# A two-layer decoder on 8 cores: grouped array tiles with wide drains in the front and in cross attention, and a recurrence solved in two 64x64 blocks

## The chip, the cores and the metric

The kernel runs on all eight cores of one Trainium2 chip. Each core takes one of eight sequences and runs the same program with the same weights; no core talks to another. The metric is the device time of the slowest core in microseconds, as the median of several runs. Below, PE is TensorE, ACT is ScalarE, DVE is VectorE, POOL is GpSimd, and SP is the engine whose queue issues the transfers from HBM.

## What is computed

Per sequence x has 256 tokens of 128 features, and a context has the same shape. Two layers of three parts follow, each part with a residual and a layer normalization:

```
# L0 attention: per token, 64 heads of 64; q and k are clipped at zero
kv  = einsum('bsid,bsjd->bsdj', k, v)
out = einsum('bsid,bsdj->bsij', q, kv) / (q . sum_i k + eps)     # then @ Wo + bo
# L0 cross attention: 16 heads of 8, softmax over 256 context tokens
# L0 feed-forward: 8 experts of 256, the two best of each token
# L1 attention: convolution, then a gated delta rule over the tokens
S = S * exp(g_t);  u = beta_t * (v_t - k_t S);  S = S + k_t u;  o_t = q_t S
# L1 cross attention: elu+1 keys and queries with prefix sums
# L1 feed-forward: 8 experts and 2 shared ones, gated by h1 * h3
```

The 64x64 matrices of the first attention belong to a single token: `sum_d q[i,d] k_sum[d]` scales q, and with q scaled by the key sum the product needs no kv matrix. All arithmetic is in float32. The recurrence is done in two chunks of 128 tokens: within a chunk a unit triangular 128x128 matrix is inverted per head, by doubling the size of the inverted blocks level by level.

## The kernel before

**Strands and order.** Each engine's program is written as generators (strands): F is the front (first attention), X prepares the context, C0 and C1 are cross attention and first experts of token tiles 0 and 1 (128 tokens each), D prepares the recurrence, S0 and S1 are its two chunks, T0 and T1 the rest of layer 1. `ORDER` (line 128) is a hand-over list such as `F:30 X:1 F:5`: every engine goes through the strands in this one order, so a strand's step that waits holds up everything behind it on its engine. Semaphores tie the engines together.

**Front.** `f_uses` (line 78) lists the uses of four PSUM banks `fb`, taken in turn. Per tile t there are 8 key uses, a key sum, 8 query and 8 value uses, 5 groups of products and the output projection. A key, query or value use is four matmuls of 128x128 weights against 128 tokens (line 337). Keys are clipped and added into `kacc` by DVE (433) and folded by a matmul (342). A query use is drained by four DVE operations of 64x256 (446), a value use by four ACT ones (389), since each half of the partitions goes to another place: even tokens lie in the lower half of `q_sb` and `v_sb`, odd ones in the upper half. In a product group PE makes 6 or 7 times two token pairs, four matmuls of 64x64 by 64x66 (356), on the four quarters of the array; the 65th column is the denominator. One bank of a group is scaled by DVE (460), the other is copied by ACT (398), scaled by POOL (494) and moved by ACT (404), back into `q_sb`. The projection is 32 matmuls whose stationary operand is every 32nd element of `q_sb` (367); `x_in` is added and normalized. For tile 0 the keys of tile 1 stand between the product groups, and the queries and values of tile 1 come after the projection of tile 0, mixed with C0.

**Cross attention.** Queries and keys lie in four places of 32 partitions per group of four heads. A step takes two heads: two matmuls of 8 rows against 256 keys (632), DVE's maximum (770), ACT's exponential with the sum (717), four transposes (641), a DVE copy (777), and four matmuls with the values (649). There are 8 such pairs per tile (`PAIRS`), and then a copy (722), transposes (655), the division (783), the output matmul and the normalization. C1 follows C0.

**Recurrence.** `s_dve` masks scores and keys of a head together into `d_MA` (1097). Each of `LEVELS = 7` levels has a mask by POOL into `d_Bm` (1172), four 128x128 matmuls (947), two copies by ACT (1029), eight matmuls (957, 959) and two DVE subtractions of 128x512 (1119). Then one solve (967), a copy, and the output (976).

**Transfers.** SP issues all loads at the start, in this order: x, the small constants' first part, four pieces of 512 KB of key weights, four of 1 MB of query and value weights, the context, more constants, `wo_sb`, the rest of the constants, `f_sb`, `g_sb` (lines 1434 to 1447). Each weight has a place of its own. Tokens are transposed on PE.

## Time and profile before

| | us |
|---|---|
| median of 3 runs | 355.24 |
| lowest and highest run | 351.49, 355.71 |
| span of the profiled execution, slowest core | 349.0 |
| spans of the eight cores in it | 340.3 to 349.0 |

The page gives no time but the span for the profiled execution. A busy row gives the time in which an engine has an instruction running. A float32 matmul has two records in the trace, so 64 records are 32 matmuls of the program; a transpose has one. In the stage table the clock is a share of 2.4 GHz, so 0.50 is 1.2 GHz. PEld is the load of the stationary operand, which runs beside PE.

### The profile page before, as it was taken

How to read it: one execution, taken by the hardware profiler on the slowest of the kernel's cores; microseconds unless marked ns; L12 is line 12 of the kernel's file. 1: busy time of each engine (PE TensorE's matmuls, PEld its weight loads, DVE VectorE, ACT ScalarE, POOL GpSimd, SP SyncE). 2: the span in 40 equal slices, each digit the busy share in tenths (PEclk: the TensorE clock that was granted, in tenths of full speed). 3: DMA queues.
4: the chain of work that ended last, by engine and by line, in shares of the span. 5: the costliest groups of instructions: out<-in, count | busy, mean ns of one | idle time of the engine just before them, and what ended most of it. 6: DMA issues, size and time to landing. Idle time of an engine off the chain costs nothing.

```text
span 349.0 us, 6457 instructions; the slowest of 8 cores (340.3 to 349.0 us)
## 1 busy us (share of the span) xinstructions
PE 271.9 (78%) x2132; PEld 235.4 (67%) x2132; DVE 187.1 (54%) x488; ACT 146.8 (42%) x362; POOL 39.8 (11%) x50
## 2 busy tenths in 40 slices
PE   1977487779898995698999395567899777779592
PEld 0967376479786874598777294336799666669592
DVE  0579647472697568313555324374744644647454
ACT  0059916240495866403433142454122131565551
POOL 0000012000100003101000101013641222001001
PEclk9999969889999997699999769565999995698798
DMA  7999998000000000000000000000000000000000
GB/s 147 317 270 329 313 353 304 25 2 1 0 0 2 0 5 3 0 2 0 0 2 1 3 0 0 0 3 1 0 2 2 1 1 2 0 1 2 0 4 15
DMA packets 3392, 18.42 MB, mean 53 GB/s; under 512 B 288, under 2 KB 1184, under 8 KB 2720
## 3 DMA queue, kind: packets, MB, share of 16 engines
q1 hardware_dynamic: 3360, 18.01, 16.9%
q8 instruction: 18, 0.29, 0.3%
q14 instruction: 14, 0.11, 0.1%
HBM read 17.88 MB, written 0.13 MB: 52 GB/s over the span
## 4 chain that ended last, share of the span: by engine, by line
PE 56%; DVE 14%; ACT 13%; issue 11%; DMA 2%; POOL 2%; DVEq 1%; SPq 0%; POOLq 0%; ACTq 0%
PE front L337 8%; PE front L367 8%; ACT v_sb L389 7%; PE back L1231 3%; PE front L356 3%; PE front L632 2%; PE front L649 2%; DMA wqkv_sb<-in_w_qkv 2%; DVE q_sb L460 2%; PE front L678 2%; PE back L959 1%; PE back L947 1%; PE back L649 1%; PE back L957 1%; PE front L641 1%
## 5 line engine op out<-in xcount | busy, mean ns | idle before, releaser
L337 PE MATMUL front<-x_inT,wqkv_sb 128*128 128x128 f32 x384 | 51.4, 292 | 6.5 <-ACT v_sb L389 4.2
L337 PEld LDWEIGHTS front<-x_inT,wqkv_sb 128*128 128x128 f32 x384 | 48.1, 204 | 9.8 <-issue 9.6
L389 ACT ACTIVATE v_sb<-front 64x256 f32<-64x256 f32 x64 | 41.3, 646 | 21.7 <-PE front L337 20.9
L446 DVE SCALAR_TENSOR_TENSOR q_sb<-front,ksum 64x256 f32<-64x256 f32 x64 | 38.2, 597 | 4.2 <-PE front L337 3.1
L367 PE MATMUL front<-wo_sb,q_sb 128*128 128x128 f32 x128 | 29.1, 392 | 0.0
L367 PEld LDWEIGHTS front<-wo_sb,q_sb 128*128 128x128 f32 x128 | 28.5, 312 | 0.2 <-issue 0.2
L510 POOL TENSOR_TENSOR mv<-mv,mhalf 128x1 f32<-128x1 f32 x12 | 6.6, 548 | 144.6 <-DVE mv L506 144.6
L356 PE MATMUL front<-v_sb,q_sb 64*64 64x66 f32 x512 | 12.7, 254 | 13.3 <-DVE q_sb L460 5.1
L1231 PE MATMUL back<-xT,g_sb 128*128 128x128 f32 x120 | 21.3, 326 | 0.8 <-DVE q_sb L1367 0.6
L356 PEld LDWEIGHTS front<-v_sb,q_sb 64*64 64x64 f32 x512 | 11.1, 163 | 15.3 <-issue 15.2
L1231 PEld LDWEIGHTS back<-xT,g_sb 128*128 128x128 f32 x120 | 18.7, 233 | 2.0 <-issue 1.9
L1172 POOL TENSOR_TENSOR wqkv_sb<-wqkv_sb,small_sb 128x512 f32<-128x512 f32 x14 | 17.9, 1296 | 17.4 <-DVE wqkv_sb L1097 8.0
L494 POOL TENSOR_TENSOR f_h<-f_h,rnorm 128x384 f32<-128x384 f32 (+1 forms) x10 | 8.7, 873 | 74.3 <-DVE rnorm L457 74.3
L404 ACT ACTIVATE q_sb<-f_h 64x192 f32<-64x192 f32 (+1 forms) x40 | 14.9, 371 | 2.1 <-POOL f_h L494 1.6
L460 DVE TENSOR_TENSOR q_sb<-front,rnorm 64x192 f32<-64x192 f32 (+1 forms) x40 | 14.7, 368 | 1.5
L1119 DVE TENSOR_TENSOR wqkv_sb<-wqkv_sb,back 128x512 f32<-128x512 f32 (+1 forms) x12 | 7.7, 644 | 11.6 <-PE back L959 11.6
L1367 DVE SCALAR_TENSOR_TENSOR q_sb<-back,small_sb,q_sb 128x128 f32<-128x128 f32 x30 | 9.1, 345 | 8.2 <-PE back L1231 3.9
L398 ACT ACTIVATE f_h<-front 128x396 f32<-128x396 f32 (+1 forms) x10 | 5.2, 524 | 19.1 <-PE front L356 19.1
L1290 ACT ACTIVATE q_sb<-back,small_sb 128x128 f32<-128x128 f32 x30 | 9.4, 363 | 9.0 <-PE back L1231 8.7
L717 ACT ACTIVATE probs<-front,nmax 128x256 f32<-128x256 f32 x16 | 7.4, 470 | 13.0 <-DVE nmax L770 13.0
L1029 ACT ACTIVATE wqkv_sb<-back 128x256 f32<-128x256 f32 x12 | 4.6, 385 | 17.7 <-PE back L947 17.4
L433 DVE SCALAR_TENSOR_TENSOR kacc<-front,kacc 128x512 f32<-128x512 f32 x14 | 9.7, 691 | 3.1 <-PE front L337 2.4
(341 smaller groups left out, 530.5 us busy)
## 6 DMA issues: line engine op xcount, KB each, us to landing
wqkv_sb<-in_w_qkv SPq DMA_DIRECT2D x4, 1024.0 KB, 16.7
g_sb<-in_g_w SPq DMA_DIRECT2D x1, 3840.0 KB, 45.8
wqkv_sb<-in_w_qkv SPq DMA_DIRECT2D x4, 512.0 KB, 8.1
wo_sb<-in_w_o SPq DMA_DIRECT2D x1, 2048.0 KB, 28.4
f_sb<-in_f_w SPq DMA_DIRECT2D x1, 2048.0 KB, 36.6
small_sb<-in_small SPq DMA_DIRECT2D x1, 1775.0 KB, 32.1
small_sb<-in_small SPq DMA_DIRECT2D x1, 1220.0 KB, 25.4
x_in<-in_x SPq DMA_DIRECT2D x1, 128.0 KB, 2.2
```

The costliest lines, as they stand in the source:

```text
L337: mm = nc.tensor.matmul(bank[:, tile(k)], wqkv_sb[:, w, (4 * m + k) * P:(4 * m + k + 1) * P], x_inT[:, tile(t)], start=True, stop=True)
L356: mm = nc.tensor.matmul(fb[(n - 1 + h) % 4][tok * HALF:(tok + 1) * HALF, k * VW:(k + 1) * VW], q_sb[rows, t2, :], v_sb[rows, t2, :], start ...
L367: mm = nc.tensor.matmul(bank[:, 0:P], o_by_j[:, :, j], wo_sb[:, j, :], start=(j == 0), stop=(j == HA // 2 - 1))
L389: ins = nc.scalar.activation(dst, src, ACT.Copy)
L404: ins = nc.scalar.activation(dst, bank_rows(stage[:, g % 2, :], g_count)[rows, :, cols], ACT.Copy)
L433: ins = nc.vector.scalar_tensor_tensor(acc, bank[:, :], 0.0, acc, ALU.max, ALU.add)
L446: ins = nc.vector.scalar_tensor_tensor(dst, src, 0.0, ks, ALU.max, ALU.mult)
L460: ins = nc.vector.tensor_tensor(dst, src[0][rows, :, cols], rn[rows, 0, :].unsqueeze(2).to_broadcast([HALF, count, 32]), ALU.mult)
L649: mm = nc.tensor.matmul(cb[3][r * 32:(r + 1) * 32, tile(g)], vpad[:, st, g, r, :], probsT[:, i % 2, j, st, :], start=(st == 0), stop=(st = ...
L1172: nc.gpsimd.tensor_tensor(d_Bm[:, t, l % 2], d_MA[:, t, :, 1, :], c("levels")[:, tile(l)].unsqueeze(1).to_broadcast([P, HD, P]), ALU.mult) ...
L1231: mm = nc.tensor.matmul(hidden_bank(t, e, w)[:, tile(kf)], g_sb[:, w, a:a + P], xT[:, tile(t)], start=True, stop=True)
L1290: ins = nc.scalar.activation(h1s[:, t, e % 2, kf, :], hidden_bank(t, e, 0)[:, tile(kf)], ACT.Identity, bias=b1[:, n:n + 1])
```

## The change

Front: `f_uses` treats both tiles at once up to the values. A key use is two matmuls with 256 moving tokens. A query or value use (8 of each, not 16) is 16 matmuls with 64 stationary columns; each pair writes the two halves of the partitions of a pair of banks, so one operation of 128x1024 drains the use. Token halves are blocks of 32 tokens now, not even and odd. A product group is drained whole, in turn by DVE, and by an ACT copy with a POOL scaling, into a separate `o_sb`. The projection is 32 x 4 matmuls on the four quarters of the array, a copy by ACT, and a fold by two matmuls. Cross attention makes the scores of all 16 heads on four row tiles, takes maxima over two banks at a time, adds them (negated) to the query as a ninth row against a key row of ones, makes the scores again in transposed form, exponentiates four times 128x1024, and has the sum as a ninth value column. The recurrence works on two diagonal blocks of 64 with `LEVELS = 6`, and solves the lower half after the upper one. x and the context arrive transposed from the host as well. The output weights are loaded twice (once for each half of the partitions, 4 MB in place of 2) over the used query and value weights, `f_sb` over the key weights, and `g_sb` late, over `v_sb`. `ORDER` is new.

```diff
-LEVELS = 7
+LEVELS = 6
...
+    keys = [("k", m) for m in range(KU)]                      # KU = 16
+    rest = [("v", 0), ("ksum",)] + [use for m in range(HA // 8) for use in (("q", m), ("v", m + 1))][:-1]
+    first, second = products(0), products(1)
+    return keys + rest + first + [("wo", 0), second[0], ("fold", 0)] + second[1:] + [("wo", 1), ("fold", 1)]
...
+                    for k in range(2):
+                        mm = nc.tensor.matmul(fb[m % 4][:, k * S:(k + 1) * S], wqkv_sb[:, 0, (2 * m + k) * P:(2 * m + k + 1) * P],
+                                              x_inT[:, :], start=True, stop=True)
+                elif kind in ("q", "v"):
...
+                    for i in range(8):
+                        for half in range(2):
+                            mm = nc.tensor.matmul(double[half * HALF:(half + 1) * HALF, i // 4, (i % 4) * P:(i % 4 + 1) * P],
+                                                  wqkv_sb[:, w, (8 * m + i) * HA:(8 * m + i + 1) * HA],
+                                                  tokens_by_half[:, :, half, :], start=True, stop=True)
...
+                        for ch, h in ((0, 0), (1, 1), (0, 1), (1, 0)):
+                            u = t * HALF + ch * QUARTER + first + k
+                            rows = slice(h * HALF, (h + 1) * HALF)
+                            mm = nc.tensor.matmul(double[ch * HALF:(ch + 1) * HALF, h, k * VW:(k + 1) * VW],
+                                                  q_sb[rows, u, :], v_sb[rows, u, :], start=True, stop=True)
...
+                        for ch, jh in ((0, 0), (1, 1), (0, 1), (1, 0)):
+                            rows = slice(ch * HALF, (ch + 1) * HALF)
+                            mm = nc.tensor.matmul(double[jh * HALF:(jh + 1) * HALF, ch, 0:D], o_sb[rows, jh * (HA // 2) + j, :],
+                                                  wo_sb[rows, jh * (HA // 2) + j, :], start=(j == 0), stop=(j == HA // 2 - 1))
...
+                    nc.scalar.activation(v_sb[:, :, 8 * m:8 * m + 8], double[:, :, :].rearrange("p b (i u) -> p u (b i)", u=P),
+                                         ACT.Copy).then_inc(sem["front_act_drained"], 1)
...
+                        ins = nc.vector.tensor_tensor(out_place(first, count), src[:, :, :, 0:HA].rearrange("p h n j -> p j h n"),
+                                                      rn.unsqueeze(1).to_broadcast([P, HA, 2, count]), ALU.mult)
...
+                for gg in range(2):
+                    for r in range(RG):
+                        mm = nc.tensor.matmul(cb[r][:, gg * S:(gg + 1) * S], qpad[rows_of(r, DX), t, 2 * half + gg, :],
+                                              kpad[rows_of(r, DX), 2 * half + gg, :], start=True, stop=True)
...
+                    nc.scalar.activation(probsT[:, t, half, banks2].rearrange("p r g n -> p r (g n)"), (back, front)[t][:, banks2, :],
+                                         ACT.Exp).then_inc(tsem["exp_done"][t], 1)
...
+                        for b in range(2):
+                            rhs = d_X[half(b), t, g, 0, h, :] if l else c("ident")[half(b), half(b)]
+                            mm = nc.tensor.matmul(bank[3 * g][half(b), half(h)], d_Bm[half(b), t, l % 2, 2 * g + h, :], rhs,
+                                                  start=True, stop=True)
...
+                    sp.wait_ge(sem["front_filled"], max(uses.index(("q", last)), uses.index(("v", last))) + 1)
+                    for ch in range(2):
+                        sp.dma_start(by_part[ch * HALF:(ch + 1) * HALF, :, k * n:(k + 1) * n, :],
+                                     wo_by_part[:, :, k * n:(k + 1) * n, :]).then_inc(sem[f"wo_loaded{k}"], 16)
```

The new `ORDER` begins `F:33 X:3 F:5 X:1 F:9 C0:1 F:1 C0:1 F:1 C0:1 F:2 C0:1 F:4 C1:2 C0:1 C1:1 C0:2 C1:1 C0:2 C1:1 C0:4`: all keys, queries and values, then three steps of X, the products of tile 0 and its projection; tile 0's turn, query and scores stand between the last products and the projection of tile 1, and from there C0 and C1 go step by step in turn. Its recurrence part has S0 seventeen steps in while S1 has ten, and T1's experts follow those of T0, as before.

## Rows read from the trace of the kernel before

**Rows 1.** The page's chain of work that ended last, by engine.
```profile
PE 56%; DVE 14%; ACT 13%; issue 11%; DMA 2%; POOL 2%; DVEq 1%; SPq 0%; POOLq 0%; ACTq 0%
```

**Rows 2.** Stages: us; busy PE, PEld, DVE, ACT, POOL (instructions); clock; DMA share; GB/s.
```profile
0.00:19.60 19.60, 10.81 (x74) 10.31 (x75) 6.27 (x14) 0.00 (x0) 0.20 (x4) 1.00 0.87 234
19.60:44.40 24.80, 16.15 (x130) 14.83 (x129) 19.45 (x33) 21.95 (x33) 0.72 (x1) 0.97 1.00 310
44.40:74.90 30.50, 23.59 (x348) 19.85 (x349) 17.18 (x47) 12.29 (x32) 4.37 (x5) 0.84 0.55 187
74.90:89.60 14.70, 14.70 (x70) 14.41 (x70) 5.24 (x11) 0.00 (x0) 0.00 (x0) 0.92 0.01 2
89.60:128.40 38.80, 34.93 (x249) 28.54 (x248) 30.80 (x53) 28.87 (x65) 1.00 (x2) 1.00 0.00 1
128.40:145.00 16.60, 9.86 (x281) 8.31 (x281) 11.06 (x37) 10.77 (x28) 4.36 (x5) 0.79 0.01 3
145.00:160.60 15.60, 15.08 (x72) 14.75 (x71) 1.56 (x6) 0.56 (x2) 0.55 (x1) 0.89 0.01 1
160.60:216.90 56.30, 45.46 (x287) 36.38 (x285) 25.92 (x77) 20.22 (x74) 3.34 (x6) 0.91 0.00 1
216.90:239.10 22.20, 13.73 (x40) 7.71 (x40) 12.63 (x35) 10.44 (x20) 3.73 (x4) 0.58 0.01 1
239.10:270.60 31.50, 29.72 (x226) 28.08 (x227) 15.54 (x29) 8.72 (x20) 12.87 (x10) 0.92 0.00 1
270.60:349.00 78.40, 57.83 (x374) 52.24 (x372) 41.47 (x147) 32.96 (x90) 8.60 (x12) 0.83 0.01 3
```

**Rows 3.** Groups of instructions by line and shape: busy us, mean ns, idle.
```profile
L389 ACT ACTIVATE v_sb<-front 64x256 f32<-64x256 f32 x64 | 41.3, 646 | 21.7 <-PE front L337 20.9
...
L446 DVE SCALAR_TENSOR_TENSOR q_sb<-front,ksum 64x256 f32<-64x256 f32 x64 | 38.2, 597 | 4.2 <-PE front L337 3.1
```

**Rows 4.** Single stretches of PE, from timeline and chain: start us, us, what.
```profile
8.44 9.22 PE L337 MATMUL front<-x_inT,wqkv_sb 128*128 128x128 f32 x64 [2.19 <-DMA wqkv_sb<-in_w_qkv]
...
97.89 1.79 PE front L337 x16
...
120.82 2.00 PE front L337 x16
...
55.00 0.93 PE L356 MATMUL front<-v_sb,q_sb 64*64 64x66 f32 x48 [1.08 <-DVE q_sb L460]
...
244.57 0.71 PE L934 MATMUL front<-wqkv_sb 32*128 32x256 f32 x8
```

**Rows 5.** Drain prices by line and shape, columns as in rows 3.
```profile
L1029 ACT ACTIVATE wqkv_sb<-back 128x256 f32<-128x256 f32 x12 | 4.6, 385 | 17.7 <-PE back L947 17.4
...
L722 ACT ACTIVATE attT<-back 128x512 f32<-128x512 f32 x1 | 0.6, 597 | 0.0
...
L1119 DVE TENSOR_TENSOR wqkv_sb<-wqkv_sb,back 128x256 f32<-128x256 f32 x2 | 0.8, 422 | 2.4 <-PE back L959 2.3
...
L1119 DVE TENSOR_TENSOR wqkv_sb<-wqkv_sb,back 128x512 f32<-128x512 f32 x10 | 6.9, 688 | 9.2 <-PE back L959 9.2
...
L494 POOL TENSOR_TENSOR f_h<-f_h,rnorm 128x448 f32<-128x448 f32 x4 | 3.7, 937 | 54.0 <-DVE rnorm L457 54.0
```

**Rows 6.** The chain in order of time, 160.6 to 217: start us, us, what.
```profile
165.39 0.89 PE front L621 x8
...
193.39 0.61 ACT attT L722
...
200.35 0.57 PE front L672 x2
...
216.87 0.99 PE back L893 x2
```

**Rows 7.** Timeline of PE in the triangle's levels of tile 0.
```profile
249.72 1.13 PE L947 MATMUL back<-wqkv_sb 128*128 128x128 f32 x8 [0.70 <-POOL wqkv_sb L1172]
...
253.17 0.68 PE L947 MATMUL back<-wqkv_sb 128*128 128x128 f32 x4
```

More of the change, by code:

```diff
@@ L105, in f_steps @@
     for use in f_uses():
-        if use[0] == "out" and use[2] == 0:
-            continue
         out += [use[0]] * (WO_SLOTS if use[0] == "wo" else 1)
@@ L283, in chained @@
             return chain
-        def by_act(use):
-            return use[0] == "v" or use[0] == "out" and use[2] == 1
         act_drains = [0]
@@ L339, in f_pe @@
                 elif kind == "ksum":
                     pe.wait_ge(sem["front_dve_drained"], dve_drains[n])
-                    for k in range(4):
-                        mm = nc.tensor.matmul(bank[:, 0:P], c("fold"), kacc[:, k, :], start=(k == 0), stop=(k == 3))
+                    pe.wait_ge(sem["first_loaded"], 16)
+                    for k in range(2):
+                        mm = nc.tensor.matmul(double[:, 0, 0:S], c("fold"), kacc[:, k, :], start=(k == 0), stop=(k == 1))
                 elif kind == "out":
-                    _, t, half, first, count = use
```

647 lines of the change are left out of this document (328 added, 319 removed).

## The prediction

> **What bounds the kernel now.** I read the page's chain of waits first, then the busy times by stage, then the rows of the instructions that fill each stage. The chain shows TensorE (PE) with just over half of the span and VectorE (DVE) and ScalarE (ACT) with 14 and 13% [rows 1]. So the kernel has several limits, and each stage has to be priced alone. The stage table cuts the 349.0 us at the points where PE changes its work [rows 2]: head and keys of tile 0 (19.6), queries and values of tile 0 (24.8), its per-token products with the keys of tile 1 (30.5), its output projection (14.7), queries and values of tile 1 mixed with cross attention (38.8), its products (16.6), its output projection (15.6), the rest of cross attention and the first experts (56.3), the recurrence's preparation (22.2), the triangle of tile 0 up to its output (31.5), and the tail (78.4). Three things are to be seen. In 19.6 to 44.4 PE is busy 16.2 us of 24.8 and ACT 22.0: drains bound it, four ACTIVATE of 64x256 at 646 ns per value use and four DVE operations at 597 ns per query use [rows 2, 3]. In the product stages PE is busy 9.9 of 16.6 us and no drain engine more than 11.1: short matmuls wait for drains in small pieces. In the projections PE is busy all 14.7 us for 32 matmuls, 0.46 us each, while a 128x128x128 matmul of the front takes 0.224 to 0.25 us at the full clock (8 in 1.79 and in 2.00 us) [rows 2, 4].
>
> The sum is against the profiled execution: its page gives the span, 349.0 us. The median of the runs shown is 355.24, 6.2 more, which I take as what lies around the span and add at the end.
>
> **Head and keys.** The first projection matmul starts at 8.44, released by the first 512 KB of key weights, and 32 matmuls take 9.22 us, 2.1 more than 32 at 0.224 [rows 4]. After: the transposed input comes by DMA and the first weight piece has 256 KB, so the start moves to about 4.5 us (bounds 3.5 and 8.4). The keys of both tiles are 32 matmuls with 256 moving columns: 32 x 0.448 = 14.3, with the same slow start 16.4. The fold for the key sum, two such matmuls, is 0.9. Stage: 21.8, so +2.2. The DVE additions into kacc (0.69 for 512 columns, by the like operation in [rows 5]) stay hidden behind 0.9 us of matmuls per use. If the weights stall, the 4 us saved at the start cover it.
>
> **Queries and values.** 16 uses, each 8 pairs of matmuls with 64 stationary columns, one pair member per half of the array's columns. No row shows 64-column tiles over all 128 rows side by side. The nearest is the product stage: 24 matmuls (48 records) on four 64x64 tiles, two of them on the same rows, in 0.93 us, or 0.155 us per four, where one alone would stream 66 columns [rows 4]. So I price a pair as one full matmul: 0.25 (lower 0.224, upper 0.50 when the halves run one after the other). 16 x 8 x 0.25 = 32.0. The drains: one ACTIVATE or DVE operation of 1024 elements per use. ACT takes 385 ns for 256 contiguous columns and 597 for 512, so 0.17 fixed and 0.83 ns an element [rows 5]; scattered, 646 ns for 256 is 1.86 ns an element. DVE takes 422 and 688, so 1.04 ns, and scattered about 1.8. A wide drain is then 1.0 to 2.1 us; the new pattern reads PSUM in steps of 512 B and writes runs of 8, so I take the upper end. Values fill one pair of banks while queries use the other: a round is the larger of two fills, 4.0, and fill plus drain, 2.0 + 2.1. The drains hide just barely. Then keys, values and prefix of cross attention stand ahead of the products: about 3.3 us of PE, which covers the last drain. Stage: 35.3 against 24.8 + 38.8 = 63.6, so -28.3. The cross attention that shared the 38.8 is charged below.
>
> **Products.** Per tile five groups. Three are drained by DVE alone: 896 elements at 1.8 ns (lower 1.04) plus the reciprocal's small steps, 2.3 us; two by an ACT copy of 924 (0.94), 0.6 of DVE, and GpSimd, which does 448 elements in 937 ns now [rows 5], so about 1.9 for 896. DVE carries 3 x 2.3 + 2 x 0.6 = 8.1, and with the first fill 8.5 per tile (bounds 6.5 and 11). 17.0 against 30.5 + 16.6 = 47.1: -30.1. About 9 us of this are the keys of tile 1, already charged in the head.
>
> **Output projection.** 32 steps of four 64x64 tiles with 128 moving columns: 0.24 per step (lower 0.224; upper 0.46, today's price, if the slow part is not today's strided weight load), twice 7.7. New: an ACT copy and two fold matmuls, 1.4 each time, and 3.5 us of cross-attention matmuls standing in it. 21.7 against 30.3: -8.6. The weights are now 4 MB in place of 2, loaded over the used query and value weights. At the 310 GB/s of 19.6 to 44.4 [rows 2] the last 1 MB, released when the last query use is filled, needs 3.4 us, with some 2 us to land, and is wanted after the 8.5 us of products plus three quarters of the first projection; this is the cover, and without it the projection waits those 5 us.
>
> **Cross attention and experts.** Today 56.3 us remain after the second projection. After, tile 0 has scores and maxima behind it and the rest of tile 0 interleaves with all of tile 1. For tile 1: normalization, turn and query as now, 160.6 to 165.4 and the query's 0.9 (5.7) [rows 6]; query drain 0.9; first scores 0.7; four DVE maxima over 1024 elements, 0.15 + 1.04 x 1.024 = 1.2 each (5.0); turning and adding the shift 1.9; turned scores 0.5; four exponentials of 1024 at 1.02 (4.1); value matmuls, 8 steps of four column tiles, 2.0; from the copy to the first expert as now, 193.4 to 200.4 (7.0) [rows 6]; about 1.5 for the hand-overs; tile 0 in between, an estimate of 5 (bounds 0 and 10). Then the experts to the next stage, 200.4 to 216.9 as now (16.5) [rows 6]. Sum 50.8: -5.5. The four-way row tiles of the scores are shown: four 32-row matmuls of 256 columns take 0.71 us together, where one after the other they would take 1.8 [rows 4].
>
> **Recurrence.** Preparation is the same, less some 0.7 in the first masks. A level of tile 0 alone lasts 253.17 - 249.72 = 3.45 us [rows 7], and between 239.1 and 270.6 PE is busy 29.7 of 31.5 us: PE bounds it. After, a 128x128x128 matmul becomes two diagonal 64x64 tiles. Such a pair costs between 0.07 (half of the 0.155 of four) and 0.155; I take 0.14, as half the array stands idle. A level is 12 pairs, 1.7 us of PE, where 12 matmuls take 2.7 to 3.0; the chain through ACT (0.28) and DVE (422 ns for 256 columns where 688 now) is about 2.5. Tile 0's five levels beyond the first with tile 1's four beside them: about 15 us of PE, with hand-overs 17. The solve takes three rounds (short matmuls 0.3, DVE 0.4, waits 0.3) and the output 1.5: 4.5. Stage 21.5: -10.0 (bounds -18 and 0). Tail: the same work, with one level less of tile 1 in it: -2.0.
>
> **Sum.** +2.2 - 28.3 - 30.1 - 8.6 - 5.5 - 0.7 - 10.0 - 2.0 = -83.0; span 266.0, and with 6.2 around it 272.2 us.
>
> **Rivals.** *Column halves run one after the other (0.07).* The pair costs 0.50: +32 in queries and values, +6 in the value matmuls of tile 1: 310 us. Against it stand the 0.155 us of four tiles, two of which share rows [rows 4]. For it: there each tile has 64 rows, not 128. The Trainium skill (TensorE: Matmul & The Clock Gate, the mechanism in Part 3) says that a weight load overlaps a running matmul only where their row groups differ; the two halves share all rows, so by that page this rival would be the case, while the row shows tiles on shared rows overlapping.
>
> *Wide drains become the bound (0.10).* At 3.6 ns an element, twice the slowest row, a drain is 3.8 us and a round 5.8 in place of 4.1: 8 x 1.7 = 14, and products 6 x 1.6 = 10: 296 us. The TensorEngine Tiling page of the Trainium skill (PSUM Bottleneck) warns of this: tiling speeds up the matmuls and not the emptying of PSUM.
>
> *Half clock (0.10).* Where PE is sparse the granted clock is low: 0.58 in 216.9 to 239.1, 0.79 in the products [rows 2]. If the tiled recurrence runs at 1.2 GHz its 10 us are gone, and the last scores and projection lose 8: 290 us.
>
> *The stages do not overlap as ordered (0.04).* Tile 0's cross attention holds tile 1's up by 20 us rather than 5: 287.
>
> *Not faster (0.02).* The drain mechanism alone would have to cost 90 us more to end over 362: with 8 rounds, 11 us each, so a drain of 13 us or 13 ns an element, seven times the slowest row.
>
> *Forecast (0.67).* Its own range is 248 to 287: pair at 0.224 (-3), drains at full rate (-8), no hold-up by tile 0 (-5), recurrence at its lower bound (-8); upwards the products at 11, the hold-up at 10 and the recurrence at -5 (+15 in all).
>
> **Numbers.** 272 us. The range of 8 in 10 is 248 to 300: it takes in the forecast, the clock, the order and most of the drain case, and leaves out the serial halves. Faster by over 2% 0.97, within 2% 0.01, slower by over 2% 0.02; 2% is about what a measurement of this kernel can tell from no change.
>
> **What would show it.** 16 query and value uses in about 32 us with PE busy nearly throughout; ACT and DVE groups of 1024 elements at 1.0 to 2.1 us; a projection step of 0.24; the product stages at 8 to 9 us; the last score stage's exponentials near 1.0 us; a level pair of both tiles near 3.4 us. The prediction fails if the pair measures 0.5, if wide drains last over 2.1 us, or if the stretch from the second projection to the preparation is not near 51 us.

## The result and the profile after

| | before | after |
|---|---|---|
| median, us | 355.03 (4 runs) | 289.61 (4 runs, 288.00 to 290.92) |
| ratio, 95% interval | | 0.819 (0.812 to 0.826) |
| span of the profiled execution, slowest core | 349.0 | 286.1 |
| spans of the eight cores | 340.3 to 349.0 | 282.1 to 286.1 |

The changed kernel takes 18% less time. 272 us was forecast with a range of 248 to 300; the time lies inside the range, 17.6 us above the forecast.

The page's chain of work that ended last, by engine and by line:

```profile
PE 61%; DVE 13%; issue 9%; ACT 8%; POOL 5%; DMA 2%; DVEq 1%; POOLq 0%; ACTq 0%
PE front L352 11%; PE front L380 7%; PE front L343 6%; PE back L1257 4%; POOL o_sb L494 3%; PE back L680 2%; PE back L641 2%; DMA x_inT<-in_xT 2%; PE back L698 1%; PE front L623 1%; PE front L369 1%; DVE q_sb L1393 1%; DVE res L887 1%; PE front L680 1%; PE back L651 1%
```

ACT fell from 13 to 8% of it, as its 64x256 drains are gone, and PE holds more of it than in [rows 1]. The stages of the changed kernel, on core 6, columns as in [rows 2]: head and keys; queries and values; context; products of tile 0; its projection; products of tile 1; its projection; cross attention and first experts; preparation; recurrence to tile 0's output; tail.

```profile
0.00:23.50 23.50, 17.88 (x64) 14.82 (x64) 12.39 (x23) 0.00 (x0) 0.20 (x4) 0.93 0.90 247
23.50:58.60 35.10, 34.15 (x518) 33.02 (x517) 10.16 (x11) 9.69 (x9) 0.73 (x1) 0.85 0.86 239
58.60:63.90 5.30, 4.02 (x21) 3.13 (x24) 1.73 (x3) 1.57 (x4) 0.00 (x0) 0.89 0.87 189
63.90:74.40 10.50, 5.21 (x260) 4.58 (x261) 6.37 (x17) 2.29 (x4) 4.89 (x2) 1.00 0.20 42
74.40:83.30 8.90, 8.90 (x271) 8.90 (x274) 3.99 (x8) 0.00 (x0) 0.00 (x0) 0.81 0.02 6
83.30:96.40 13.10, 7.49 (x284) 6.19 (x277) 6.99 (x20) 2.43 (x4) 5.59 (x4) 0.92 0.01 3
96.40:107.90 11.50, 11.34 (x272) 10.58 (x272) 4.22 (x4) 0.03 (x1) 0.28 (x1) 0.74 0.01 4
107.90:168.40 60.50, 46.90 (x466) 39.73 (x466) 23.29 (x74) 21.42 (x54) 3.89 (x7) 0.74 0.18 66
168.40:190.40 22.00, 14.14 (x52) 7.80 (x53) 11.92 (x36) 10.54 (x20) 2.65 (x4) 0.58 0.00 0
190.40:212.20 21.80, 19.44 (x429) 17.46 (x430) 11.60 (x31) 6.03 (x18) 6.43 (x9) 0.91 0.02 4
212.20:286.10 73.90, 52.60 (x391) 46.06 (x389) 37.99 (x146) 32.06 (x88) 6.83 (x11) 0.80 0.01 3
```

| step of the prediction | forecast, us | measured, us |
|---|---|---|
| head and keys (without the key sum) | 20.9 | 23.5 |
| key sum, queries, values, context | 36.2 | 40.4 |
| products, both tiles | 17.0 | 23.6 |
| output projections | 21.7 | 20.4 |
| rest of cross attention, first experts | 50.8 | 60.5 |
| preparation | 21.5 | 22.0 |
| triangle and solve, to tile 0's output | 21.5 | 21.8 |
| tail | 76.4 | 73.9 |
| span | 266.0 | 286.1 |

The expert part of the cross-attention row, from tile 1's first expert to the preparation, took 16.1 us where 16.5 were forecast; all of that row's miss lies before it, 44.4 us (107.9 to 152.3) where 34.3 were forecast. The groups by line and shape in queries and values (ACT and DVE), then in the products:

```profile
L447 DVE SCALAR_TENSOR_TENSOR q_sb<-front,ksum 128x1024 f32<-128x1024 f32 x7 | 8.6, 1224 | 19.4 <-PE front L352 19.4
L403 ACT ACTIVATE v_sb<-front 128x1024 f32<-128x1024 f32 x8 | 8.4, 1051 | 22.1 <-PE front L352 22.0
...
L380 PE MATMUL front<-wqkv_sb,o_sb 64*64 64x128 f32 x256 | 8.9, 306 | 2.8 <-POOL o_sb L494 2.8
...
L494 POOL TENSOR_TENSOR o_sb<-f_h,rnorm 128x896 f32<-128x896 f32 x2 | 5.2, 2608 | 35.2 <-DVE rnorm L459 35.2
```

A wide drain moves 1024 columns in 1.05 us (ACT) and 1.22 us (DVE). The 64x256 drains of [rows 3] took 646 and 597 ns for a quarter of the columns and half of the partitions, so 41.3 + 38.2 us of them became 8.4 + 9.8. Both engines now wait for PE (22.1 and 19.4 us of idle). The projection waits 2.8 us for POOL, which takes 2.6 us for a group.

### The profile page after: what moved, and what is told of

It is laid out like the page before. It is cut to its first block, busy times and chain, and to the rows that moved or that the text cites. A ratio compares the mean times of both kernels' runs of the same rounds, so it can differ in the third digit from the quotient of the medians.

```text
span 286.1 us, 7724 instructions; the slowest of 8 cores (282.1 to 286.1 us)
## 1 busy us (share of the span) xinstructions
PE 222.1 (78%) x3004; PEld 192.3 (67%) x3004; DVE 130.7 (46%) x367; ACT 86.1 (30%) x201; POOL 31.5 (11%) x42
## 4 chain that ended last, share of the span: by engine, by line
PE 61%; DVE 13%; issue 9%; ACT 8%; POOL 5%; DMA 2%; DVEq 1%; POOLq 0%; ACTq 0%
PE front L352 11%; PE front L380 7%; PE front L343 6%; PE back L1257 4%; POOL o_sb L494 3%; PE back L680 2%; PE back L641 2%; DMA x_inT<-in_xT 2%; PE back L698 1%; PE front L623 1%; PE front L369 1%; DVE q_sb L1393 1%; DVE res L887 1%; PE front L680 1%; PE back L651 1%
## 5 line engine op out<-in xcount | busy, mean ns | idle before, releaser
L352 PE MATMUL front<-x_inT,wqkv_sb 128*64 128x128 f32 x512 | 32.9, 298 | 1.0 <-DVE ksum L442 1.0
L352 PEld LDWEIGHTS front<-x_inT,wqkv_sb 128*64 128x64 f32 x512 | 32.2, 152 | 2.0 <-issue 1.8
L343 PE MATMUL front<-x_inT,wqkv_sb 128*128 128x256 f32 x64 | 18.0, 454 | 5.6 <-DMA x_inT<-in_xT 5.6
L1257 PE MATMUL back<-xT,v_sb 128*128 128x128 f32 x120 | 21.0, 320 | 1.7 <-ACT q_sb L1316 0.8
L380 PE MATMUL front<-wqkv_sb,o_sb 64*64 64x128 f32 x512 | 19.2, 320 | 3.4 <-POOL o_sb L494 3.4
L380 PEld LDWEIGHTS front<-wqkv_sb,o_sb 64*64 64x64 f32 x512 | 18.5, 165 | 4.4 <-issue 4.4
L1257 PEld LDWEIGHTS back<-xT,v_sb 128*128 128x128 f32 x120 | 18.3, 228 | 3.1 <-issue 2.9
L343 PEld LDWEIGHTS front<-x_inT,wqkv_sb 128*128 128x128 f32 x64 | 14.8, 233 | 8.3 <-issue 5.6
L447 DVE SCALAR_TENSOR_TENSOR q_sb<-front,ksum 128x1024 f32<-128x1024 f32 x8 | 9.8, 1224 | 22.4 <-PE front L352 22.4
L403 ACT ACTIVATE v_sb<-front 128x1024 f32<-128x1024 f32 x8 | 8.4, 1051 | 22.1 <-PE front L352 22.0
L437 DVE SCALAR_TENSOR_TENSOR f_h<-front,f_h 128x512 f32<-128x512 f32 x15 | 10.4, 691 | 5.8 <-PE front L343 5.0
L1197 POOL TENSOR_TENSOR wqkv_sb<-wqkv_sb,small_sb 128x256 f32<-128x256 f32 x12 | 8.6, 734 | 14.6 <-DVE wqkv_sb L1111 7.3
## 6 DMA issues: line engine op xcount, KB each, us to landing
wqkv_sb<-in_w_qkv SPq DMA_DIRECT2D x4, 1024.0 KB, 15.6
v_sb<-in_g_w SPq DMA_DIRECT2D x1, 3840.0 KB, 14.6
```

The lines of the kernel that those rows point to most:

```text
L343: mm = nc.tensor.matmul(fb[m % 4][:, k * S:(k + 1) * S], wqkv_sb[:, 0, (2 * m + k) * P:(2 * m + k + 1) * P], x_inT[:, :], start=True, stop ...
L352: mm = nc.tensor.matmul(double[half * HALF:(half + 1) * HALF, i // 4, (i % 4) * P:(i % 4 + 1) * P], wqkv_sb[:, w, (8 * m + i) * HA:(8 * m ...
L380: mm = nc.tensor.matmul(double[jh * HALF:(jh + 1) * HALF, ch, 0:D], o_sb[rows, jh * (HA // 2) + j, :], wo_sb[rows, jh * (HA // 2) + j, :], ...
L403: nc.scalar.activation(v_sb[:, :, 8 * m:8 * m + 8], double[:, :, :].rearrange("p b (i u) -> p u (b i)", u=P), ACT.Copy).then_inc(sem["fron ...
L437: ins = nc.vector.scalar_tensor_tensor(acc, bank[:, :], 0.0, acc, ALU.max, ALU.add)
L447: ins = nc.vector.scalar_tensor_tensor(q_sb[:, :, 8 * m:8 * m + 8], double[:, :, :].rearrange("p b (i u) -> p u (b i)", u=P), 0.0, ksum[:, ...
```

## The experiments

**What was disputed.** Three steps had missed: cross attention (+9.7), the products (+6.6), queries and values with the head (+6.8). The first batch (column halves, recurrence, POOL groups) and the third (the second order, four edits) each ran beside the changed kernel on their chip. The second (first order, filling matmuls, late load, three edits) and the last variant ran on two other chips without it; they are compared by their ratio to the kernel before.

**The yardstick.** 

> The changed kernel once more, as the yardstick beside the variants on the same chip: ratio to the kernel before near 0.82 (0.81 to 0.83), a profiled span near 286 us.

Measured: 291.7 us, 0.828 (0.822 to 0.834). Again beside the third batch:

> The changed kernel again, as the yardstick for the two variants of this batch on the same chip: ratio 0.82 to 0.83 to the kernel before. If instruction loading stalls PE where queries and values run at the full clock, cores whose queries and values end early (before 56 us) show the stall of 2 to 6 us in the first products, and cores with clock 0.81 in that stage don't.

Measured: 290.8 us, 0.830 (0.824 to 0.835). In its profile PE stands still in the first products, a stall taken up below, on cores 5 and 6 (5.6 and 3.7 us), which end their queries and values at 55.7 and 56.1 us; but cores 2, 4 and 7 do so too (55.5 to 56.0), without it. An early end goes with the stall and does not suffice for it. Core 1 stands still 2.4 us elsewhere, at 40.9 us in queries and values.

**The two column halves one after the other.**

```diff
-                    for i in range(8):
-                        for half in range(2):
+                    for half in range(2):
+                        for i in range(8):
```

> Queries and values with the two column halves one after the other: in each use first the eight matmuls of the one half, then the eight of the other; same matmuls, same drains. Theory 'two tiles on the same rows but different columns run at the same time only when they stand next to each other': a pair now costs 0.225 to 0.26 us, one 64-column matmul alone costs about the same, so a use goes from 2.1 to about 4.1 us, the 16 uses last 16 x 2 = 32 us longer, and the kernel ends near 318 us. Rival 'a 64-column matmul costs half a 128-column one, whatever stands beside it': no change, 290 us. A second reading: where the array is only half in use, the granted clock, 0.81 to 0.86 in this stage of the changed kernel, should be nearer 1.00 if it is the density of the work that lowers it, and stay at 0.81 if it is a matter of time since the start.

Measured: 300.1 us, 0.859 (0.856 to 0.862), 8.4 us more than the yardstick. ACT's value drains mark every second use. Timeline of ACT on core 6, first this variant, then the yardstick (start us, us, what):

```profile
40.91 1.05 ACT L403 ACTIVATE v_sb<-front 128x1024 f32<-128x1024 f32 x1 [4.42 <-PE front L352]
46.37 1.05 ACT L403 ACTIVATE v_sb<-front 128x1024 f32<-128x1024 f32 x1 [4.41 <-PE front L352]
```

```profile
40.35 1.05 ACT L403 ACTIVATE v_sb<-front 128x1024 f32<-128x1024 f32 x1 [2.50 <-PE front L352]
43.91 1.05 ACT L403 ACTIVATE v_sb<-front 128x1024 f32<-128x1024 f32 x1 [2.51 <-PE front L352]
```

Two uses, 32 matmuls, take 5.46 us apart and 3.56 us in pairs, both at granted clock 1.00. A 64-column matmul costs 0.171 us alone, and a pair on both halves 0.222, not twice 0.171. So the halves do overlap when they stand next to each other, for a factor of 1.54, and neither expectation of this run was right: alone a 64-column matmul is neither as dear as the pair nor half of it. The second reading of that expectation finds 1.00 over most of this stage here; but cores 4 to 7 of the yardstick have 1.00 there too, so this doesn't tell what lowers the clock. The stage became 14 to 15 us longer (47.7 us against 32.7 and 33.5, medians over the cores), but the kernel only 8.4. A typical core ended 12 us later (296.5 against 284.3); the yardstick's slowest cores had lost 4 to 6 us to a stall that this variant does not have. That stall is the next thing.

**The recurrence of the kernel before.** 128x128 blocks, seven levels, one solve.

> The changed kernel with the recurrence of the kernel before: 128x128 blocks, seven levels, one solve; front, cross attention, transfers and the order of the steps as in the changed kernel. Theory of the prediction (the two blocks save 10.0 us up to the output of tile 0 and 2.0 in the tail, with 0.7 in the masks): 12 to 13 us slower than the changed kernel, some 302 us. Rival 'half clock' (the tiled recurrence runs at the lower clock and gives its gain back): 0 to 4 us slower.

Measured: 308.0 us, 0.881 (0.878 to 0.884): 16.2 us more than the yardstick. Two windows of its core 6, from tile 0's first level mask to the transposes of its output, and the rest (columns as in [rows 2]); below them the same cuts on core 6 of the changed kernel. Both cuts lie some microseconds off those of the stage table.

```profile
185.10:227.40 42.30, 35.71 (x270) 32.90 (x271) 23.23 (x45) 11.19 (x25) 18.55 (x15) 0.92 0.01 2
227.40:303.20 75.80, 55.30 (x332) 49.46 (x332) 37.31 (x138) 32.13 (x87) 6.36 (x10) 0.79 0.01 3
```

```profile
186.80:217.10 30.30, 22.70 (x495) 20.12 (x495) 17.62 (x47) 8.85 (x25) 10.38 (x14) 0.89 0.01 3
217.10:286.10 69.00, 50.46 (x340) 44.37 (x340) 35.24 (x138) 31.19 (x85) 5.13 (x9) 0.78 0.01 3
```

In the medians over the cores the first stretch is 42.3 against 30.5 us and the tail 75.9 against 70.7. The two blocks save 12 us up to the output and 5 in the tail. The half-clock rival falls for the recurrence: 0.89 against 0.92 of the clock in that stretch.

**One POOL group per tile.**

```diff
-    return use[0] in ("v", "wo") or use[0] == "out" and OUT_GROUPS.index(use[2:]) % 2 == 1
+    return use[0] in ("v", "wo") or use[0] == "out" and OUT_GROUPS.index(use[2:]) == 1
```

> In each tile's products only the second group goes by the ACT copy and the POOL scaling; the fourth is scaled by DVE straight from PSUM. In the changed kernel the products last 10.5 and 13.1 us where 8.5 each were predicted, and each stretch ends with the projection waiting for POOL. Theory 'the serial chain ACT copy, DVE reciprocal, POOL scaling through one staging buffer bounds the products': without its second turn the projection starts 1.5 to 2 us earlier per tile, 3 to 4 us in all, about 286 us. Rival 'DVE is the bound, as the prediction had it': DVE gets 2 x 1.6 us more to do, so 0 to 3 us slower.

Measured: 288.5 us, 0.823 (0.818 to 0.827); the interval meets the yardstick's. The trace is clearer. From tile 0's first product to its projection a core without a stall takes 9.9 us in place of 10.6. POOL is gone from in front of the projection and DVE stands there (core 1):

```profile
72.51 0.85 PE L380 MATMUL front<-wqkv_sb,o_sb 64*64 64x128 f32 x16 [2.08 <-DVE o_sb L463]
```

So POOL was the last to end, but DVE followed 0.7 us behind it. Each theory had half of it, and the gain is 0.7 us for tile 0 and 0.2 for tile 1; a larger one is not shown.

**A stall that no edit had made.** In the yardstick's trace four cores, and less so a fifth, stand still in the first products. PE's timeline on core 6 (start us, us, what; the wait has no releaser), and the windows around it, whose last two columns are the share of the transfer engines in use and GB/s:

```profile
61.60 1.73 PE L369 MATMUL front<-v_sb,q_sb 64*64 64x66 f32 x99
...
68.94 3.60 PE L369 MATMUL front<-v_sb,q_sb 64*64 64x66 f32 x109 [5.61 <-issue]
```

```profile
64.00:66.00 2.00, 0.00 (x0) 0.00 (x0) 0.50 (x1) 0.00 (x0) 0.00 (x0) 1.00 0.89 193
66.00:68.00 2.00, 0.00 (x0) 0.00 (x0) 0.00 (x0) 0.00 (x0) 0.00 (x0) 0.70 0.31 70
68.00:70.00 2.00, 1.06 (x39) 1.06 (x43) 0.00 (x0) 0.25 (x1) 0.00 (x0) 0.50 0.00 0
```

PE stops near 63.3, the weights thin out from 66.5 us (the last packet ends at 67.7), and PE goes on at 68.9, at 1.2 GHz by then. The records hold a queue of the program's own instructions beside the queue of the weights (packets, MB, share):

```profile
q1 hardware_dynamic: 4816, 19.45, 23.2%
q8 instruction: 25, 0.41, 0.6%
```

The trace also has the time of each of these 25 packets of 16 KB, and it names what PE waited for. In the 13 profiles of the changed kernel and its variants, all cores, 24 of 104 cores pause for 0.59 to 6.43 us in the first products. All 24 do so at one place in the program, behind the 99th matmul record of the products, and all go on 1.28 to 1.56 us after the fifth packet of q8 has landed. On each of the other 80 cores that packet had landed at least 1.58 us before PE passed the place, which it did with 0.07 us of idle time at most. For the five cores of the yardstick and two more:

| profile, core | PE stops, us | fifth packet starts, lands | PE goes on | after the landing |
|---|---|---|---|---|
| yardstick, 0 | 62.9 | 61.99, 63.31 | 64.78 | 1.48 |
| yardstick, 4 | 63.9 | 66.17, 67.51 | 68.97 | 1.46 |
| yardstick, 5 | 60.7 | 61.70, 62.98 | 64.41 | 1.43 |
| yardstick, 6 | 63.3 | 66.20, 67.49 | 68.94 | 1.45 |
| yardstick, 7 | 61.6 | 63.58, 64.83 | 66.13 | 1.29 |
| old recurrence, 4 | 61.8 | 65.44, 66.70 | 68.26 | 1.56 |
| last variant, 0 | 59.2 | 57.47, 58.34 | 59.81 | 1.47 |

The five stalls of 2.2 to 3.0 us near 40 us, in queries and values, are of the same kind: each is at the same record of PE and ends 1.5 to 1.8 us after the second packet has landed. The fifth packet itself takes 0.9 to 1.4 us on these cores; it is its start that is late. What holds the start up is the question of the next edit.

**Less traffic beside the products.** The first experts' weights are wanted near 136 us and were loaded beside the output weights.

```diff
-                    if k == 2:
-                        sp.wait_ge(sem["front_filled"], KU)
-                        sp.dma_start(f_sb...)
...
-                sp.wait_ge(sem["front_filled"], uses.index(("out", 1, *OUT_GROUPS[-1])) + 1)
+                sp.wait_ge(sem["front_filled"], uses.index(("wo", 1)) + 1)
+                sp.dma_start(f_sb...)
```

> Only one transfer moves: the first experts' weights (2 MB), issued in the changed kernel after the second piece of the output weights, are issued when the second projection is filled, near 108 us, and are wanted near 136 us. In the first batch the changed kernel showed, on the four cores of one die and on core 0, PE standing still 1.9 to 5.6 us in the first products (61 to 69 us) with no releaser in the records, and starting again when the transfers of the output weights ended (67 us); the same stall shows in two other variants and not in the slower one with the columns apart, nor in the profile of the changed kernel in which queries and values ran at clock 0.81. The records show PE's own instructions coming by a transfer queue of their own (25 packets of 16 KB). Theory 'PE has run out of instructions, whose loading is held up by the weights': with 2 MB less in that stretch the transfers end some 7 us earlier, the stall is gone on every core, and the slowest core ends 3 to 5 us earlier: ratio 0.815. Rival 'the stall is something else, or the transfers end too late all the same': no change, 0.828.

Measured: 288.2 us, 0.822 (0.817 to 0.827); the interval meets the yardsticks' 0.828 and 0.830, so the gain in the end time, about 2 us, is not clear of the noise. From the first product to the projection all eight cores take 10.6 us, where the yardstick's took 10.6 to 16.8. But the changed kernel's first profile had no stall on any core either, and two variants of this chip without the edit had one long stall each; that all eight cores are free of it shows little by itself. The packets show more: in the median over the cores the fifth one starts at 57.1 us (55.5 in the variant with three edits), where in the two variants of this chip that keep the old load it starts at 59.1 and 59.7. So the packet comes 2 to 4 us earlier when less weight traffic is on its way, as the theory has it. Two cores stand still 2.6 and 2.8 us elsewhere, in queries and values, as core 1 of the second yardstick had, and the slowest core is one of them.

**Filling PE's idle stretch.**

```diff
+            if t:
+                for _ in range(10):
+                    nc.tensor.matmul(cb[0][:, 0:P], ident, ident, start=True, stop=True)
             turn_pe(pe, t, 1, cb[2][:, 0:P])
             yield "turn"
+            if t:
+                for _ in range(2):
+                    nc.tensor.matmul(cb[0][:, 0:P], ident, ident, start=True, stop=True)
```

> Twelve matmuls of 128x128x128 on the identity, into a bank that is free then, stand in PE's program where it waits for tile 1's normalization (10, about 2.6 us, the whole gap of 2.7) and for the query's input (2). They compute nothing that is used. In the changed kernel the granted clock falls to 0.50 from there, 112.4 us, to about 136. Theory 'the idle stretch of 2.7 us behind the second projection lets the clock fall, and cross attention pays for it': the clock stays at 0.8 to 1.0 over 112 to 125, its matmuls (some 13 us of PE at 0.50 in 112 to 128) take 4 to 6 us less, and 3 to 5 us of this show in the end time, a ratio near 0.815. Rival 'the chain of DVE maxima (1.22 us), ACT exponentials (0.97 us) and hand-overs sets the pace': 0 to 1 us. Third: the clock falls all the same, since the gaps behind are as long; no change.

Measured: 286.7 us, 0.819 (0.814 to 0.824). Core 2 in windows of 4 us from 112; the same windows of the changed kernel's core 2 all have 0.50:

```profile
112.00:116.00 4.00, 2.48 (x52) 2.08 (x50) 3.10 (x4) 0.93 (x2) 0.00 (x0) 1.00 0.01 4
116.00:120.00 4.00, 3.34 (x48) 2.75 (x48) 0.57 (x2) 2.44 (x4) 0.00 (x0) 0.74 0.01 2
120.00:124.00 4.00, 3.84 (x66) 2.96 (x64) 2.33 (x2) 0.54 (x2) 0.00 (x0) 0.50 0.01 4
```

Since the cores do not reach the same work at the same time, the same three groups of matmuls are compared: tile 1's query, its first scores, and tile 0's turned scores, on core 2 of this variant and of the changed kernel.

```profile
110.87 1.13 PE L619 MATMUL front<-xT,small_sb 128*128 128x128 f32 x8
...
112.95 1.15 PE L629 MATMUL front<-kpad,qpad 8*128 8x256 f32 x16 [0.51 <-DVE qpad L769]
113.88 1.10 PE L647 MATMUL back<-qpad,kpad 9*128 9x128 f32 x32
```

```profile
111.88 2.05 PE L613 MATMUL front<-xT,small_sb 128*128 128x128 f32 x8 [0.52 <-ACT xT L524]
...
114.88 2.09 PE L623 MATMUL front<-kpad,qpad 8*128 8x256 f32 x16
116.72 1.96 PE L641 MATMUL back<-qpad,kpad 9*128 9x128 f32 x32
```

With PE kept at work behind the projection the clock falls to 1.2 GHz 10 to 12 us behind it, where it falls 3 to 5 us behind it in the changed kernel, and these groups take little more than half their time. Tile 0's value matmuls start 14.6 us behind the projection in the median over the cores (13.9 to 14.7), against 16.6 to 17.4 in seven profiles with the old code in this stretch (none of their 56 cores under 15.6). Then the clock falls all the same. From the end of the second projection to the preparation the median core takes 57.6 us; in the seven profiles with the old code it takes 58.0 to 61.2 us (59.2 in the changed kernel's first profile, 61.2 and 60.1 in the yardsticks), so this stretch varies by 3 us of itself. The gain is 2 to 3 us in its first part, and about as much is left at its end (2.6 from the mean of the seven medians). The rest of the stage stayed at half clock. It was not filled: the eight PSUM banks hold scores there.

**The order in cross attention.**

```diff
-    C1:2 C0:1 C1:1 C0:2 C1:1 C0:2 C1:1 C0:4 C1:1 C0:1 C1:1 C0:2 C1:2
+    C1:2 C0:1 C1:1 C0:2 C1:1 C0:1 C1:1 C0:1 C1:1 C0:1 C1:1 C0:6 C1:2
```

> Only the order of the steps in cross attention differs: tile 1's shift stands right behind tile 0's value matmuls, its two turned-score steps stand between tile 0's unturn, scale and back steps, and tile 0's normalization and turn come after them. In the changed kernel tile 1's shift transposes start at 130.2 us where its maxima end at 126.9, and its second turned scores stand behind tile 0's last transpose, which waits for the normalization; its exponentials end at 141.0. Theory 'the order holds tile 1 up': shift at 128.5, exponentials done near 137, so 3 to 4 us less from the second projection to the preparation, a ratio to the kernel before of 0.816 to 0.82 where the changed kernel has 0.828 in the first batch. Rival 'half clock, not order': PE is busy with the same matmuls at 1.2 GHz either way, tile 0 loses what tile 1 gains, 0 to 1 us.

Measured: 290.5 us, 0.831 (0.825 to 0.836), no gain. Yet what it was meant to do it did. On core 2 tile 1's last exponentials start at 132.76, 26.7 us behind the projection's end (106.05), and end at 28.7 (also the median over the cores), where the medians of the changed kernel's three profiles are 31.6 to 32.8. The timeline shows where these 3 to 4 us went:

```profile
132.76 1.94 ACT L719 ACTIVATE q_sb<-front 128x1024 f32<-128x1024 f32 x2 [1.04 <-PE front L641]
...
135.98 0.45 PE L520 MATMUL back<-small_sb,res 128*128 128x128 f32 x1 [2.70 <-DVE res L515]
...
137.47 2.06 PE L680 MATMUL back<-xT,wqkv_sb 128*128 128x128 f32 x8
...
139.45 3.64 PE L651 MATMUL front<-q_sb,vpad 128*32 128x128 f32 x64
```

Tile 1's value matmuls (L651) are ready at 134.7 and start at 139.45, since tile 0's transpose (L520, waiting for its normalization) and its first two experts (L680) stand ahead of them in the list.

**The values ahead as well.** In the list tile 1's value step now precedes tile 0's last transpose, and its unturn, scale, back and normalization move up by two of tile 0's experts.

> The order of the earlier variant with tile 1's shift first, and now tile 1's value matmuls too stand ahead of tile 0's last transpose and first experts; tile 1's unturn, scale, back and normalization move up by two of tile 0's experts. In the earlier variant the exponentials of tile 1 ended 28.7 us behind the second projection, where the changed kernel takes 33.5, and yet nothing came of it: the value matmuls stood behind tile 0's first two experts, which wait for tile 0's normalization, and began 4.8 us after the last exponential. Theory 'the hand-written order holds tile 1 up, at each of these places': values right behind the exponentials, the first expert of tile 1 near 41 us after the second projection instead of 44.4, and the preparation 2 to 4 us earlier: ratio 0.815 to 0.822 where the changed kernel has 0.828. Rival 'PE and ACT are full in the expert stretch, so that what tile 1 gains tile 0 loses': 0 to 1 us.

Measured: 288.5 us, 0.827 (0.822 to 0.831) beside 290.8 us, 0.830. In the trace tile 1's value matmuls end 31.3 us behind the projection, where three profiles of the changed kernel have 35.0 to 37.1, so the order does what it was meant to. Of this about 2 us reach the preparation, 58.2 us where the yardstick of its batch has 60.1, within what this stretch varies by from profile to profile. The end time doesn't confirm it: three cores of this profile had the stall in the first products (13.7 to 16.3 us to the projection), and they were the slowest.

**Together.** Three edits (the first order, the late load, one POOL group):

> Three edits at once on the changed kernel: the order of cross attention with tile 1's shift first, the late load of the first experts' weights, and one POOL group per tile in the products. If the three act in different stretches, their gains add up: 3 to 4, 3 to 5 and 2 to 3 us, some 280 us, a ratio near 0.80. If the clock takes back what the stages give (denser work, lower clock), less than half of it: 0.815 to 0.82.

Measured: 287.0 us, 0.817 (0.812 to 0.823): less than half of the hoped sum; the first order, which gave nothing by itself, is one of the three. Four edits (the second order, the twelve filling matmuls, the late load, one POOL group):

> Four edits at once on the changed kernel: this order, the twelve idle-filling matmuls behind the second projection, the late load of the first experts' weights, one POOL group per tile in the products. By what each gave alone (2 to 4, 3, 2, 2 us): 9 to 10 us less than the changed kernel if they add up, about 280 us, a ratio near 0.80; 0.81 if the clock takes half of it back.

Measured: 281.3 us, 0.800 (0.793 to 0.806), against 290.8 us, 0.830 for the changed kernel on the same chip: 9.5 us less, and clear of the noise. From the projection to the preparation it takes 56.2 us, from the first product to the projection 9.8 to 10.0 on six cores and 13.2 and 13.3 on the two that still stall.

**The last piece of the weights later.**

```diff
+                    if k == 3:
+                        sp.wait_ge(sem["front_filled"], uses.index(("out", 0, *OUT_GROUPS[3])) + 1)
                     last = 2 * (k + 1) - 1
```

> The variant with four edits, and a fifth: the last piece of the output weights (1 MB, two transfers) is issued when the fourth group of tile 0's products is filled, near 68 us, where the variant before issues it at 58 us, and is wanted when the first projection is three quarters done, near 79 us. In the four-edit variant cores 5 and 7 still stood still 2.8 and 3.1 us in the first products, between 63.5 and 66.3 us, and started again some 2 us after this piece had landed. Theory 'PE's instructions wait behind the weights in the transfer engines': with no weights moving between 58 and 68 us no core shows a stall there, and the slowest core ends 2 to 3 us earlier: ratio 0.792 to 0.795, some 278 us. Rival 'the stall has another cause': it stays, ratio 0.80. If the piece comes too late, PE waits before the last quarter of the first projection instead.

Measured: 291.7 us, 0.834 (0.831 to 0.837), so the forecast time was missed by far, and this variant isn't one to take from its time. In the profiled execution cores 2 to 5 were granted 0.81 of the clock, or 0.50, from 14 to 17 us up to about 170 us, and ended at 288.0 to 290.6; the other four had the full clock through queries and values and ended at 271.7 to 274.6, earlier than any core of the four-edit variant but one (273.1). Windows of core 1, then of core 2:

```profile
25.00:50.00 25.00, 24.98 (x448) 24.50 (x448) 8.57 (x7) 6.76 (x7) 0.73 (x1) 1.00 0.86 221
```

```profile
25.00:50.00 25.00, 24.05 (x358) 23.56 (x358) 6.70 (x7) 7.23 (x7) 0.73 (x1) 0.81 0.73 206
```

The same holds in all seven runs of this variant: two to six cores end some 15 us late at a mean clock of 0.74 to 0.78, and always whole pairs (0 and 1, 2 and 3, 4 and 5, 6 and 7). The chip gives such pairs to the kernel before too: its median was 357.7 us in this batch and 349.2 in the one before it, with pairs at a mean of 0.80 to 0.83 in 8 of 12 runs. So the chip has a part in it; whether the edit has one was not settled. For the stall the run is in keeping with the rest. The four full-clock cores reached the products at 56.8 to 57.4 us, earlier than any stalled core had. On three of them the fifth packet had landed by 53.1 us, and they do not pause there; on core 0 it started only at 57.47, with the transfer engines at rest, and there PE pauses 0.63 us:

```profile
57.45 1.73 PE L369 MATMUL front<-v_sb,q_sb 64*64 64x66 f32 x99
59.81 0.46 PE L369 MATMUL front<-v_sb,q_sb 64*64 64x66 f32 x13 [0.63 <-issue]
```

It is the same 99th record at which core 6 of the yardstick had stood still for 5.6 us. So an idle transfer path does not by itself bring the packet early; what starts a packet is not in the records.

## Why the prediction was right, and where it was not

**Right: the direction, the range, and what carried it.** The pair of column tiles was priced at 0.25 us with bounds 0.224 and 0.50; it measured 0.222 at the full clock and 0.26 at 0.81. The row on which the price rested was tiles sharing rows in the products [rows 4], and it held for tiles of 128 rows. The serial-halves rival is dead, but the page that spoke for it was not idle talk: the Trainium skill (TensorE: Matmul & The Clock Gate, Part 3, mechanism) lets a weight load overlap a running matmul only across different row groups. The runs agree in so far as the pair costs 0.222 us and not the 0.171 of one matmul, and differ from it in that the pair is far from twice that.

**Right: the drains.** 1.0 to 2.1 us was the range, the upper end was taken, the lower end was measured (1.05 and 1.22), in spite of the new pattern in PSUM. The rival that wide drains become the bound, with the Trainium skill's TensorEngine Tiling (PSUM Bottleneck) beside it, does not hold in queries and values. In the products it does in a small way: DVE and POOL, not PE, end them.

**Right: the recurrence.** -10.0 up to the output was forecast and the stages give -9.7; undone alone, 11.8 to the transposes behind it (11.3 to the stage's own end). The tail's -2.0 was too small: -4.5 by the stages, -5.2 by the undoing. A likely reason, not shown by a run of its own: tile 1's levels are shorter there too, and the prediction charged only the one level less.

**Wrong: the rest of cross attention, 50.8 us forecast, 60.5 measured.** This is the step that failed, by half of the whole 20.1 us. Its hold-up by tile 0 was entered as "an estimate of 5 (bounds 0 and 10)", and the tiled matmuls at prices of the full clock: query 0.9, first scores 0.7, turned scores 0.5. On core 6 of the changed kernel the same steps show:

```profile
112.33 1.56 PEld L613 LDWEIGHTS front<-xT,small_sb 128*128 128x128 f32 x8 [0.68 <-issue]
112.36 1.82 PE L613 MATMUL front<-xT,small_sb 128*128 128x128 f32 x8 [0.52 <-ACT xT L524]
...
115.13 2.09 PE L623 MATMUL front<-kpad,qpad 8*128 8x256 f32 x16
...
132.97 2.09 PE L641 MATMUL front<-qpad,kpad 9*128 9x128 f32 x32
```

and the window over them, in which tile 0's own matmuls fill 12.3 us:

```profile
112.40:136.30 23.90, 20.21 (x216) 16.30 (x217) 8.61 (x14) 5.89 (x8) 0.60 (x2) 0.50 0.01 2
```

Two things were wrong in these terms. One is the clock. The half-clock rival had named this cause and the wrong place: it looked at the recurrence, and of cross attention only at the last scores. In the prediction's own view the clock was 0.91 in this stage [rows 2], with other matmuls than those that stand there after the change. The other is the count: in the filled variant, at the full clock, the groups took 1.13, 1.15 and 1.10 us and still not 0.9, 0.7 and 0.5. The 0.71 us of [rows 4] is the price of four score matmuls, and a first group has eight of them; a group of turned scores has sixteen. The value matmuls took 2.7 where 2.0 was entered, and tile 0, entered as 5, has 12.3 us of matmuls in that window, somewhat under half of it due to the clock (an estimate from 1.96 and 1.10 us for the same group). Measured shares of the 9.7: filling one idle stretch gave 2 to 3, a better order about 2. The two with the other edits brought the stretch from about 60 to 56.2. Some 5 us stay, and how they divide between the clock and the miscounted terms was not tested.

**Wrong in size: the products, 17.0 forecast, 23.6 measured.** POOL's 896 elements were scaled from [rows 5] to 1.9 us and took 2.6: 2.9 ns an element where that row has 2.1. The chain ACT copy, DVE reciprocal, POOL scaling through one `stage` was not laid out in time. It is not the whole miss: with one POOL group DVE ends tile 0's products, at 9.9 us and not 8.5. Tile 0 stayed within the bound of 11 (10.5), tile 1 passed it (13.1), where normalization, query and scores of tile 0 share DVE and PE.

**Wrong in size: queries, values and head, +6.8.** The first matmul started at 5.6 us (forecast 4.5), the context's stretch took 5.3 us (3.3 were entered), and the forecast clock was 1.00. Where the clock was 0.81, a use takes 2.1 us, where it was 1.00, 1.78. In the first profile 0.81 lay over 36.0 to 58.6; on cores 4 to 7 of the first yardstick it lay over 18 to 34 us, and the rest of queries and values had 1.00. These four cores gained 2 us by it and lost 4 to 6 to the stall: they came to the place in the products before the instruction packet did.

**The sum.** +2.6 head, +4.2 queries to context, +6.6 products, -1.3 projections, +9.7 cross attention, +0.5 preparation, +0.3 recurrence, -2.5 tail: +20.1, and 266.0 + 20.1 = 286.1. Around the span lay 3.5 us and not 6.2, which leaves 17.4 of the 17.6 that the time is above the forecast; the rest is rounding.

## What to carry to other kernels

Price a tiled matmul from tiles that share rows in the trace at hand: halving the stationary columns does not halve the cost (0.171 against 0.222 us for the pair), so the gain comes only from neighbours that run together. Count the matmuls of a group in the code before taking a row's price for it. When a change replaces what PE does in a stage, don't carry over the old stage's clock; price it at 1.2 GHz too. And in an order written out by hand, a step made ready earlier gains nothing until the step behind it moves too: read who stands next in the list.

## What the runs showed of the hardware

**PE can stand still for want of instructions.** With weights in flight beside short matmuls, PE stood still for 1.9 to 6.4 us on up to five of eight cores, with no releaser in the records. The times of the packets of q8 show what it waited for: all 24 pauses at this place ended 1.28 to 1.56 us after the fifth packet of instructions landed, and on the 80 cores where it landed earlier there was none. That weight traffic delays the packets rests on less: with 2 MB moved out of the stretch the packet started 2 to 4 us earlier, and yet two cores of the four-edit variant stalled with it (2.8 and 3.1 us).

**A granted clock of 0.81 comes and goes by pairs of cores.** 0.81 lasted through whole stages on some cores while others of the same die had 1.00: in the last run's profile cores 0 and 1 of the first die had 1.00, 2 and 3 had 0.81. In the yardsticks' profiles too, the two cores of a pair have their stretches of 0.81 in queries and values within 0.4 us of each other. The Trainium skill (TensorE: Matmul & The Clock Gate, Part 1) states a limit of 13/16 for dense matmuls on three or more cores of a die. The figure of 13/16 agrees with the 0.81 of these rows. That it takes the whole die does not: it took two of its four cores.

**Twelve matmuls that compute nothing save about 3 us.** (Ratio 0.819 beside 0.828 and 0.830, from other chips.) Placed where PE would have idled 2.7 us, they moved the fall to 1.2 GHz from 3 to 5 us behind the second projection to 10 to 12 us behind it.
